# Adding the first mixture's up bias on VectorE from a broadcast copy instead of with a TensorE pass, and turning each block one step later

### Which function is being tuned?

```python
def _L0_ffn_ref(x, W1, b1, W2, b2, Wr, br):      # E = 8, D = 128, H = 256, top 2
    xf = x.reshape(-1, Dd)
    logits = xf @ Wr + br
    topk_val, topk_idx = jax.lax.top_k(logits, K)
    scores = jax.nn.softmax(topk_val, axis=-1)
    h = jnp.einsum('nd,edh->enh', xf, W1) + b1[:, None, :]
    a, g = jnp.split(h, 2, axis=-1)
    act = jax.nn.silu(a) * g
    out_e = jnp.einsum('enh,ehd->end', act, W2) + b2[:, None, :]
    ...
x = x + jnp.tanh(g_xattn[0]) * _L0_xattn_ref(_layernorm(x, axis=-1), ctx_1024, ...)
x = x + jnp.tanh(g_ffn[0]) * _L0_ffn_ref(_layernorm(x, axis=-1), ...)
x = x + jnp.tanh(g_xattn[1]) * _L1_xattn_ref(...)
x = x + jnp.tanh(g_ffn[1]) * _L1_ffn_ref(...)
```

### What does the change do?

The first bias of all experts is loaded once, broadcast to all 128 partitions, as plain float32 (a 2 MB transfer in place of 16 small ones). The fourth pass of each block's up result is left out; VectorE instead adds the bias while it moves the block's 512 columns from PSUM to a new double buffer, `UPB`, and silu and product read that buffer. For the column of the bias VectorE reads each block's expert number into a register. The turn and all that follows move one step of the pipeline later, and the product comes after the next block's addition. The second bias is still split in two parts, but in two steps of four experts each, so that six of the eight bias steps inside the attention go and the other two are narrower.

```diff
--- before.py
+++ after.py
@@ -137,7 +137,7 @@
 
         OWN = [None, None]
         with ExitStack() as early:
-            OWN[0] = [early.enter_context(nc.sbuf_tensor(f"OWN0{k}", [128, E * 2 * H], f32r)) for k in range(3)]
+            OWN[0] = [early.enter_context(nc.sbuf_tensor(f"OWN0{k}", [128, E * 2 * H], f32r if k < 2 else f32)) for k in range(3)]
         with ExitStack() as late:
             OWN[1] = late.enter_context(nc.sbuf_tensor("OWN1", [128, 2 * E * 2 * H], f32))
             OWNR = late.enter_context(nc.sbuf_tensor("OWNR", [128, 512], f32r))
@@ -154,8 +154,9 @@
         WRLO = sb("WRLO", [128, 2 * 128], f32r)
         BRB = sb("BRB", [128, E])
         FILL = WT[:, 1024:1024 + 4 * ROW]
-        STG = WT[:, 1544:2184]
-        BHI = WT[:, 0:640].bitcast(f32r)
+        STG = WT[:, 1544:2056]
+        BHI = WT[:, 0:512].bitcast(f32r)
+        UPB = [ARENA[:, 2048:2560], ARENA[:, 1536:2048]]
         BEFORE, ONES = WT[:, 2184:2312], WT[:, 2312:2440]
         XNT = WT[:, 2440:2440 + N]
         POSF = WT[:, 2696:2824]
@@ -256,7 +257,7 @@
                      "neg_kept qk_ready qk_done v_ready v_done s_ready neg_done exp_done recip_done norm_done "
                      "ta_ready tb_ready pta_done ptb_done ot_ready ot_done acc_ready tail_chain tail_done "
                      "w1raw_loaded w1hi_split w1lo_split w1raw_loaded1 w1hi_split1 w1lo_split1 "
-                     "bias_loaded bias_hi bias_lo fill_done const_set rows_set "
+                     "b1_loaded add_done bias_loaded bias_hi bias_lo fill_done const_set rows_set "
                      "pay_ready xr_ready xr_done lr_ready rk_ready pow_done dve_chain pick_chain "
                      "cnt_ready cnt_done table_chain "
                      "xt_ready hi_done lo_done up_ready sil_done act_done at_ready atc_done yp_ready yo_done "
@@ -637,10 +638,8 @@
                     dve_probs(dve, b - 1, PAIRS - 1)
                 if hp == 3 and not first:
                     dve_stats(dve, X, (b - 1) * QB, QB, G_ATT + b - 1, (s("tail_done"), b))
-                if routed and hp == (2 if final else 5):
+                if b in (1, 2) and hp == 5:
                     dve_bias_rows(dve, b - 1)
-                if final and hp == 5:
-                    dve_bias_rows(dve, b)
                 if hp == 6 and routed:
                     dve_route_choice(dve, b - 1, bV)
                 if hp == 0 and routed == 2:
@@ -842,21 +841,19 @@
             pool.indirect_dma_start(out=XG[0], out_offset=bass.IndirectOffsetOnAxis(PIDX[odd][:, t, w:w + 1].bitcast(u32), 0),
                                     in_=PAY[odd][:, t, w, :], in_offset=None).then_inc(s(f"xg_done{odd}"), 16)
 
-        def dve_bias_rows(dve, e):
-
-            waits_alone(dve, s("rows_set"), (s("bias_loaded"), 64 * (e + 1)), at=6)
+        def dve_bias_rows(dve, half):
+
+            waits_alone(dve, s("rows_set"), (s("bias_loaded"), 32 * (half + 1)), at=6)
             dve.tensor_copy(BHI, STG).then_inc(s("bias_hi"), 1)
-            waits_alone(dve, s("rows_set"), (s("bias_hi"), e + 1), at=6)
-            for dst, cols in ((BIAS1[:, ds(e * 2 * H, 2 * H)], slice(0, 2 * H)), (BIAS2[:, ds(e * D, D)], slice(2 * H, 640))):
-                i = dve.scalar_tensor_tensor(out=dst, in0=BHI[:, cols].bitcast(f32), scalar=LESS[:, 0:1], in1=STG[:, cols],
-                                             op0=ALU.mult, op1=ALU.add)
-            i.then_inc(s("bias_lo"), 1)
-
-        def bias_load(sp, e):
-            at_least(sp, s("bias_lo"), e)
+            waits_alone(dve, s("rows_set"), (s("bias_hi"), half + 1), at=6)
+            dve.scalar_tensor_tensor(out=BIAS2[:, half * 512:half * 512 + 512], in0=BHI.bitcast(f32), scalar=LESS[:, 0:1], in1=STG,
+                                     op0=ALU.mult, op1=ALU.add).then_inc(s("bias_lo"), 1)
+
+        def bias_load(sp, half):
+            at_least(sp, s("bias_lo"), half)
             for part in (0, 32):
-                sp.dma_start(STG[part:part + 1, 0:2 * H], m0_b1[ds(e, 1), :]).then_inc(s("bias_loaded"), 16)
-                sp.dma_start(STG[part:part + 1, 2 * H:640], m0_b2[ds(e, 1), :]).then_inc(s("bias_loaded"), 16)
+                sp.dma_start(STG[part:part + 1, :], m0_b2[half * 4:half * 4 + 4, :].rearrange("(a e) d -> a (e d)", a=1)
+                             ).then_inc(s("bias_loaded"), 16)
 
         def dve_table_counts(dve, phase, bank, col):
             more = 0 if phase in FIRST + MIDDLE else BLK - 1
@@ -969,12 +966,10 @@
         def pe_block_up(pe, g, e):
             m = g // NB
             pe.wait_ge(s("lo_done"), g + 1)
-            at_least(pe, s("act_done"), g - 1)
+            at_least(pe, s("act_done" if m else "add_done"), g - 1)
             w = ds(e * 2 * H, 2 * H)
             for k, (l_, r_) in enumerate(((XH, W1HI), (XL, W1HI), (XH, W1LO))):
-                l = pe.matmul(bU[g % 2][:, :], l_[m][g % 2], r_[m][:, w], start=k == 0, stop=m == 1 and k == 2)
-            if m == 0:
-                l = pe.matmul(bU[g % 2][:, :], SEL, BIAS1[:, ds(e * 2 * H, 2 * H)], start=False, stop=True)
+                l = pe.matmul(bU[g % 2][:, :], l_[m][g % 2], r_[m][:, w], start=k == 0, stop=k == 2)
             l.then_inc(s("up_ready"), 1)
 
         def pe_block_turn(pe, g):
@@ -1002,9 +997,9 @@
             act.activation(XH[g // NB][g % 2], bX[g % 2][:, 0:BLK], ACT.Copy).then_inc(s("hi_done"), 1)
 
         def act_block_silu(act, g):
-            act.wait_ge(s("up_ready"), g + 1)
+            act.wait_ge(s("up_ready" if g >= NB else "add_done"), g + 1)
             at_least(act, s("act_done"), g - 1)
-            act.activation(SILU[g // NB][g % 2], bU[g % 2][:, 0:H], ACT.Silu).then_inc(s("sil_done"), 1)
+            act.activation(SILU[g // NB][g % 2], (bU if g >= NB else UPB)[g % 2][:, 0:H], ACT.Silu).then_inc(s("sil_done"), 1)
 
         def act_block_turned(act, g):
             act.wait_ge(s("at_ready"), g + 1)
@@ -1025,8 +1020,13 @@
         def dve_block_gated(dve, g):
             dve.wait_ge(s("sil_done"), g + 1)
             at_least(dve, s("at_ready"), g - 1)
-            dve.tensor_tensor(ACTB[g // NB][g % 2], bU[g % 2][:, H:2 * H], SILU[g // NB][g % 2], ALU.mult
+            dve.tensor_tensor(ACTB[g // NB][g % 2], (bU if g >= NB else UPB)[g % 2][:, H:2 * H], SILU[g // NB][g % 2], ALU.mult
                               ).then_inc(s("act_done"), 1)
+
+        def dve_block_biased(dve, g, e):
+            dve.wait_ge(s("up_ready"), g + 1)
+            at_least(dve, s("act_done"), g - 1)
+            dve.tensor_tensor(UPB[g % 2], bU[g % 2][:, :], BIAS1[:, ds(e * 2 * H, 2 * H)], ALU.add).then_inc(s("add_done"), 1)
 
         def pool_block_scatter(pool, g):
             m = g // NB
@@ -1058,7 +1058,7 @@
             pe_block_x(pe, 1)
             pe.wait_ge(s("neg_done"), 4 * B * PAIRS)
             pe.wait_ge(s("w1lo_split"), E)
-            pe.wait_ge(s("bias_lo"), E)
+            pe.wait_ge(s("bias_lo"), 2)
             pe.wait_ge(s("const_set"), 5)
             pe.wait_ge(s("w2_loaded"), 32)
             pe_block_up(pe, 0, expert[0])
@@ -1068,14 +1068,14 @@
             pe_route_ranks(pe, last - 1, bR, N + D)
             pe.wait_ge(s("pta_done"), B * PAIRS)
             pe.wait_ge(s("ptb_done"), B * PAIRS)
-            for i in range(NB + 2):
+            for i in range(NB + 3):
                 if 0 < i < NB:
                     load(i + 1)
                     pe_block_up(pe, i, expert[i])
                 if i + 2 < NB:
                     pe_block_x(pe, i + 2)
-                if 1 <= i <= NB:
-                    pe_block_turn(pe, i - 1)
+                if 2 <= i <= NB + 1:
+                    pe_block_turn(pe, i - 2)
                 if i == 3:
                     pe_route_transposed(pe, last, bR, 0, PAY[1])
                 if i == 4:
@@ -1083,10 +1083,10 @@
                 if i == 5:
                     pe_route_ranks(pe, last, bR, 32)
                     pe_counts(pe, bR, 64)
-                if i >= 2:
-                    if i == 2:
+                if i >= 3:
+                    if i == 3:
                         pe.wait_ge(s("ot_done"), B * PAIRS)
-                    pe_block_down(pe, i - 2, expert[i - 2])
+                    pe_block_down(pe, i - 3, expert[i - 3])
 
         def act_blocks(act):
             last = B - 1
@@ -1095,15 +1095,15 @@
             act_block_hi(act, 1)
             act_block_silu(act, 0)
             act_out(act, last, PAIRS - 1)
-            for i in range(NB + 2):
+            for i in range(NB + 3):
                 if 0 < i < NB:
                     act_block_silu(act, i)
                 if i + 2 < NB:
                     act_block_hi(act, i + 2)
-                if 1 <= i <= NB:
-                    act_block_turned(act, i - 1)
-                if i >= 2:
-                    act_block_answer(act, i - 2)
+                if 2 <= i <= NB + 1:
+                    act_block_turned(act, i - 2)
+                if i >= 3:
+                    act_block_answer(act, i - 3)
```

(19 more changed lines are left out.)

### What did one profiled run look like?

How to read it: one execution, slowest core, us unless ns; L and a number is a source line. 1 busy time by engine, 2 the same in 40 slices (tenths; PEclk the granted TensorE clock), 3 DMA queues, 4 the chain that set the end, 5 groups by cost and what they waited for, 6 DMA issues and landing times. The chain is left out here.

```text
span 711.4 us, 14265 instructions
## 1 busy us (share of the span) xinstructions
PE 547.7 (77%) x3813; PEld 435.4 (61%) x3813; DVE 415.6 (58%) x1789; ACT 342.8 (48%) x1142; POOL 384.3 (54%) x623
## 2 busy tenths in 40 slices
PE   2979979798898979887788999267789715497990
PEld 2757767576776757665577788146666614375770
DVE  3566666666666666667654233379989763562323
ACT  3646556564655656454444565145654202254660
POOL 6344446556555655645647444235775672666550
PEclk9999999999999999999999999769999855697995
DMA  8109800292000000000021320510110011123216
GB/s 264 20 11 334 308 24 9 89 381 91 20 14 26 10 30 7 13 16 9 24 53 58 81 64 30 164 46 21 39 31 1 15 38 44 39 67 84 75 31 177
DMA packets 50221, 50.81 MB, mean 71 GB/s; under 512 B 5520, under 2 KB 36531, under 8 KB 50147
## 3 DMA queue, kind: packets, MB, share of 16 engines
q1 hardware_dynamic: 33250, 27.93, 13.6%
q10 hardware_dynamic: 12192, 12.99, 5.4%
q0 software_dynamic: 4704, 9.00, 3.7%
HBM read 22.29 MB, written 28.52 MB: 71 GB/s over the span
## 5 line engine op out<-in xcount | busy, mean ns | idle before, releaser
L670 POOL TENSOR_SCALAR ARENA<-ARENA,RCP 128x128 f32<-128x128 f32 (+1 forms) x256 | 112.5, 455 | 145.8 <-DVE RCP L633 145.8
L522 ACT ACTIVATE ARENA<-ARENA,NEGM 128x128 f32<-128x128 f32 (+1 forms) x256 | 114.1, 447 | 136.7 <-DVE NEGM L611 136.7
L611 DVE CUSTOM_DVE_ANT_0 ARENA<-bank,MB 128x128 f32<-128x128 f32 (+1 forms) x256 | 75.9, 352 | 14.7 <-PE bank L345 13.2
L322 PE MATMUL bank<-SPLITS 128*128 128x256 f32 x384 | 63.9, 303 | 13.4 <-DVE SPLITS L576 12.5
L322 PEld LDWEIGHTS bank<-SPLITS 128*128 128x128 f32 x384 | 50.5, 193 | 34.1 <-issue 18.5
L345 PE MATMUL bank<-ARENA 64*128 64x128 f32 (+1 forms) x512 | 60.0, 354 | 9.8 <-ACT ARENA L473 9.8
L374 PE MATMUL bank<-ARENA 128*64 128x256 f32 (+1 forms) x512 | 55.8, 338 | 12.7 <-DVE ARENA L529 12.0
L529 DVE COPY ARENA<-bank 128x384 f32<-128x384 f32 x128 | 63.6, 538 | 2.5 <-PE bank L355 2.4
L633 DVE RECIPROCAL RCP<-RSUM 128x4 f32<-128x4 f32 x64 | 11.4, 178 | 91.2 <-ACT ARENA L522 90.3
L726 POOL TENSOR_TENSOR RSTD<-MV,HALF 128x4 f32<-128x4 f32 (+1 forms) x32 | 31.9, 996 | 59.6 <-DVE MV L720 59.5
L355 PE MATMUL bank<-ident,ARENA 128*128 128x128 f32 x384 | 56.4, 284 | 3.5 <-POOL ARENA L670 3.5
(11 more groups left out here) (284 smaller groups left out, 1320.0 us busy)
## 6 DMA issues: line engine op xcount, KB each, us to landing
slots<-WT ACTq DMA_DIRECT2D x1, 8840.0 KB, 27.4
slots<-WT SPq DMA_DIRECT2D x1, 8320.0 KB, 31.3
RAW<-slots SPq DMA_DIRECT2D x39, 65.0 KB, 1.9
OWN<-slots SPq DMA_DIRECT2D x39, 65.0 KB, 1.9
W1RAW<-in_L_ffn_W SPq DMA_DIRECT2D x8, 256.0 KB, 2.7
CS<-in_ctx SPq DMA_DIRECT2D x8, 128.0 KB, 2.1
X<-in_x ACTq DMA_DIRECT2D x4, 256.0 KB, 11.4
ARENA<-answers SPq DMA_DIRECT2D x4, 256.0 KB, 4.1
```

The source lines that it names most:

```text
L322: last = pe.matmul(bK[:, side * N:(side + 1) * N], l[:, cols], r[:, tok:tok + N], start=k == 0, stop=k == 2)
L522: act.activation(SP[k][:, c:c + w], SP[k][:, c:c + w], ACT.Exp, bias=NEGM[k][:, i:i + 1], scale=-1.0, accum_out=RSUM[k][:, i:i + 1]).then_ ...
L611: dve.tensor_tensor_reduce(out=SP[k][:, c:c + w], in0=bS[i // 2][:, q * T:q * T + w], in1=m, scale=-DH ** -0.5, scalar=HUGE, op0=ALU.add, ...
L670: last = pool.tensor_scalar(SP[k][:, c:c + w], SP[k][:, c:c + w], RCP[k][:, i:i + 1], 1.0, ALU.mult, ALU.mult)
```

### How long did it take before?

| | before |
|---|---|
| median of 3 runs | 711.01 us (709.14 to 712.08) |
| profiled execution, its own time | 713.3 us |
| its span in the trace | 711.4 us |
| busy: TensorE, VectorE, ScalarE, GpSimd | 77%, 58%, 48%, 54% |
| first mixture, first up pass to last down pass | 358.7 to about 448 us, 39 blocks |
| busy between 406 and 416 us: TensorE, VectorE, ScalarE, GpSimd | 10.00, 3.11, 6.12, 4.98 us of 10 |
| the same between 386 and 396 us | 6.83, 1.96, 3.49, 6.57 us of 10 |
| granted TensorE clock, the two stretches | 1.00 and 0.89 |

### What was expected?

TensorE set the mixture's pace before; a VectorE loop of about 2.15 us a block would after. Mixture plus 9 us (8 + 3 + 1, less 3), attention minus 7: plus 2 us, 713 us, range 704 to 722.

### Did it help?

Slower: a run takes 1.7% more time than it did.

The changed kernel takes 722.76 us (median of 4 runs, 720.38 to 724.41) against 710.94 us before: a ratio of 1.0168, 95% interval 1.0134 to 1.0202, so 11.8 us slower. The forecast was 713 us with a range up to 722.

A forecast was written before the change was run, and what follows sets the result against it.

The forecast's parts named there:

- the loop: Mixture, VectorE: addition, silu, high part, low part, previous product, next addition, nothing hiding them; 1.9 us with hand-overs, before the register read.
- The steady pace: First mixture: about 2.15 us a block in place of 1.95, 39 x 0.2 = 8 us more.
- the wrong ring: Mixture: VectorE's work and waits from one addition to the next, 1.9 us, taken to set each block's time.
- the expert read: VectorE reading the expert into a register before each addition: 0.2 to 0.3 us more a block.
- The price of the addition itself: VectorE adding the bias to a block's 512 columns: about 0.7 us.
- The first blocks: First nine blocks of the mixture: some 10 us of VectorE's routing and table work, 3 us more.
- The pause near 390 us: Mixture: a stop of about 3 us in the kernel before, expected to go.
- The removed pass: Mixture: the bias pass holds TensorE some 0.2 us a block; by TensorE alone 39 x 0.2 = 8 us.
- The attention: Before the mixture: bias steps no longer hold VectorE, about 1.2 us in each of six steps, minus 7 us.
- The longer pipeline: Mixture: the added pipeline step costs 1 us more.

### Why was the prediction wrong?

The sign was right, though "slower" had a chance of only 0.45, and the size was not: plus 2 us was forecast, plus 11.8 us measured, from 710.94 to 722.76 us. The step that failed is the price of the loop that the addition puts into the pipeline: 8 us for a slower steady pace and 3 us for the routing work in the first blocks were far too little.

**The main cause.** The change put an addition of 0.69 us between the up pass and the silu, in a pipeline in which ScalarE makes the high part of block i + 2 only after the silu of block i. So every block runs through addition, silu, high part, low part and product one after another, over three engines, while TensorE waits. Exchanging the silu and the high part on ScalarE, with no work added or taken away, brings the changed kernel from 722.76 to 710.65 us; reading the expert number a block earlier alone brings it to 716.37, and both to 705.99 us. With the mixture's half of the change undone and the attention's half kept (the fourth pass at its size, on other data, so that the first bias is missing) the kernel took 697.16 us, so the mixture's half costs 25.6 us, and the order of the work and the place of the read account for 16.8 of them.

**The steady pace (forecast 2.15 us a block, measured 2.29, before 1.96).** The prediction forecast 8 us more for all 39 blocks; the 23 blocks from block 15 on alone took 7.5 us more. It found the loop and summed the wrong ring. It counted what VectorE does from one addition to the next, 1.9 us, and added 0.2 to 0.3 us for the expert read. The ring that closes is a longer one of two blocks through TensorE: up pass, addition, silu, high part, low part, product, turn, down passes, next up pass but one, 4.51 us in the trace, 2.26 us a block. It includes a gap of 0.31 us on TensorE before the up pass, where TensorE reads its own expert number and where the kernel before shows none; that the read makes the gap was not tested. Two runs show that the ring serves two blocks and not one. With the read out of the way the pace stayed at 52.0 us for 23 blocks against 52.6. With the addition cut from 512 to 128 columns, 0.40 us shorter, a block took 0.22 us less, half, as in a ring that serves two blocks. The price of the addition itself was right, 0.69 us measured for about 0.7. Nor is that price unusual: the Trainium skill ("VectorE: DVE Perf Modes", section on the TRN2 errata) gives (N + 151) / 0.96 ns for a float32 tensor_tensor addition, 691 ns at N = 512, and the trace of the changed kernel agrees with 692 ns on average.

**The first blocks (forecast 3 us for the routing work on top of 0.2 us a block, so about 5.4 us; measured 15.2 us more up to block 12).** This is the largest miss. From the up pass of block 0 to that of block 12 the kernel before took 29.1 us and the changed one 44.3. The prediction knew of some 10 us of routing and table work on VectorE, but not that TensorE had worked on beside it before the change (2.2 us idle in that stretch), and it priced the read there as in the steady part. That work stands between a product and the next addition. In the changed kernel most of these steps are followed by a gap of 0.6 to 0.9 us before the addition, and reading a block earlier left 0.15 us of the last one, 0.86 us long, and gave 4.8 us up to block 15. TensorE stands up to 3.62 us for a product there, 13.1 us of idle time in all up to block 12, and its granted clock falls to 0.50, the 1.2 GHz level, from 382 to 392 us; three up matmuls take 1.63 us there in place of 0.96. The Trainium skill ("TensorE: Matmul & The Clock Gate", section "Loop structure matters more than you think") shows a loop with a long wait for a DMA between the matmuls, after which they run cold. Here the waits are for VectorE and shorter, and the trace agrees in kind, with the clock of 0.50 in that stretch. The clock is part of the loss and of what the two edits give back: between 380 and 390 us it was 0.52 in the changed kernel, 0.67 with the read earlier, 0.87 with the high part first and 1.00 with both, and up to block 12 TensorE's equally many matmuls took 31.22 us of busy time in the changed kernel and 26.55 with both edits, 4.7 us less of the 10.2 us that the stretch became shorter. How much of that stood on the ring, no run separates.

**The pause near 390 us (forecast: gone, 3 us).** The size came out: from block 12 to block 15 the changed kernel takes 6.8 us, before 10.8. But it is hardly a gain of the new pipeline: with the old pipeline and the lighter attention these blocks took 7.4 us. In the kernel before ScalarE stood 3.49 us there for an earlier scatter; in the changed kernel GpSimd, which starts the scatters, stood 3.34 us for ScalarE, since the blocks came so slowly.

**The removed pass (forecast 8 us by TensorE alone).** Too large. With neither pass nor addition, in the old pipeline and with the lighter attention, the kernel took 692.71 us against 697.16 with the pass: 4.5 us, 3.4 of them between the first and the last up pass. The pass held TensorE for 0.23 us, but about half of it came back as waits before the weights of the up pass (5.5 us in 23 blocks in place of 2.8), so a block took 1.84 us in place of 1.95. The prediction took "no idle time" to mean that every row of the engine is worth its length.

**The attention (forecast minus 7 us, from the bias steps that no longer hold VectorE).** Right in kind and near in size: the first up pass starts 9.1 us earlier in the changed kernel, and 6.8 to 10.2 us earlier in all seven traces with the lighter attention (348.5 to 351.9 us, before 358.7). The wait of TensorE for the copied probabilities fell from 5.3 us in seven waits to 1.3 in two, the one for GpSimd's scaling from 3.2 to 0.4 us, 6.8 us together; the rest of the 9.1 us was not traced to a wait.

**The longer pipeline (forecast 1 us).** It costs 2.2 us: 14.6 us from the last up pass to the first sum of answers in place of 12.4.

The loss hides a gain. The attention's half was worth 14.3 us alone (697.16 us against 711.47 of the kernel before on the same chip), of which 3.6 us lie in a part of the trace that the change does not touch and stay unexplained. What the mixture's half costs, 25.6 us by the medians, is 22.1 us between the two traces: 14.4 us in the first 15 blocks, 7.8 in the steady part and 2.2 behind the last up pass, less 2.3 us by which the first up pass came earlier. What still parts the version with both edits (705.99 us) from the one with the old pipeline and its bias pass (697.16 us) is 8.8 us. In the two traces the mixture parts them by 9.6 us: 3.9 in the first 15 blocks, 3.5 in the steady part and 2.3 behind the last up pass. In the steady part of the version with both edits TensorE shows a gap of some 0.3 us before every second up pass, where its own expert read stands; moving that was not tried, so these 8.8 us stay open.

### What carries over to other kernels?

When work moves from the engine that sets the pace to one that idles, idle time is not the measure of what it costs: write down every ring that closes through the program orders of all engines, also the ones that span two blocks, and divide each by the blocks it serves. A step put between two engines also delays whatever stands behind the waiting instruction in the other engine's program; moving the independent instruction ahead of the waiting one was worth 12 us here. A change made of two halves should be timed by halves: one of these gained 14 us and the other lost 26.

### What did the runs show of the hardware?

Reading a register from memory on VectorE can be seen in the time: behind a table instruction of 0.24 us the next instruction stood 0.86 us, and 0.15 us with the read moved away, so some 0.7 us, while behind the product the gap was 0.30 us, and next to nothing of it was on the ring (0.03 us a block). On TensorE, where the same read stands ahead of each up pass, the kernel before shows no gap there in its steady part; the changed kernel shows 0.31 to 0.47 us, and the version with both edits some 0.3 us before every second one. That the read makes this gap is argued from the program's order and was not isolated.

A granted clock of 0.50 can stand beside high busy time: from 382 to 392 us of the changed kernel TensorE's rows fill 8.30 of 10 us, three up matmuls taking 1.63 us in place of 0.96. Up to block 12 the mean clock was 0.98 before, 0.77 in the changed kernel and 0.95 with both edits.
